# The last sequence of an audio tower is taken in two halves of tokens, and its last output blocks together

## The diff under test

`halves(b)` is 2 for the last sequence and 1 for the others. For the last sequence every step from the shift on takes a half of the tokens (two blocks): first attention goes through all pairs of heads with the first 256 queries, each unit taking two blocks of keys in the two halves of a bank, then again with the other 256 queries; shift, context, sums, layer norms 2 to 4, Gelu, gate, late attention, router's hidden layer and the first two expert layers come in two parts. The router's choice stays in one part. In the last sequence the causal logits are taken in six parts, ScalarE does their ReLU and GpSimd masks the four diagonal blocks (before, VectorE did both in one operation). The last layer of the last sequence's experts opens all four output blocks at once, in the banks that attention has left, and goes through them pair of experts by pair of experts. All five tables are new, for all sequences. Warm steps of sequences 2 and 3 go from 18 + 6 + 6 + 14 + 9 products to 7 + 10 + 4 + 4. The core of the diff (the step functions not shown only take `tokens_of(b, k)` or `blocks_of(b, k)` in place of the whole):

```diff
...
-scores@3.13 e1@0.0 av@1 gate@2 y@2.0 scores@3.14 y@2.1 scores@3.15 ctx@3.13 ctx@3.14 ctx@3.15 y@2.2 e1@0.1 vo@3.0
-sums@3.0 y@2.3 vo@3.1 e1@0.2 vo@3.2 xt4@1 vo@3.3 e2@0.0 e2@0.2 rh@1 e1@1.0 o@0.0 e1@1.1 o@0.1 rl@1 xt2@3 o@0.2 hid@3
-warm@2.18 e2@1.0 o@0.3 warm@2.6 gate@3 y@3.0 xt3@2 y@3.1 zl@2 y@3.2 y@3.3 vl@2 e1@1.2 lg@2.0 lg@2.1 lg@2.2 lg@2.3 e2@1.2 av@2
-warm@2.6 xt3@3 o@1.0 zl@3 vl@3 o@1.1 o@1.2 lg@3.0 xt4@2 lg@3.1 lg@3.2 rh@2 o@1.3 lg@3.3 rl@2 e1@2.0 e1@2.1 av@3 e1@2.2
-e2@2.0 e2@2.2 warm@2.14 o@2.0 xt4@3 o@2.1 rh@3 o@2.2 e1@3.0 e1@3.1 rl@3 e1@3.2 o@2.3 e2@3.0 e2@3.2 warm@2.9 o@3.0 o@3.1
-o@3.2 o@3.3 osum@3.1
...
+scores@3.11 lg@1.2 hid@2.0 lg@1.3 scores@3.12 max@3.15 ctx@3.10 ctx@3.11 shift@3.7 av@1.0 sums@3.0 scores@3.13 vo@3.0
+gate@2.0 y@2.0 vo@3.1 scores@3.14 ctx@3.12 ctx@3.13 scores@3.15 y@2.1 ctx@3.14 ctx@3.15 y@2.2 e1@0.1 vo@3.2 sums@3.1
+y@2.3 vo@3.3 e1@0.2 xt4@1.0 e2@0.0 e2@0.2 rh@1.0 xt2@3.0 o@0.0 rl@1 xt2@3.1 o@0.1 hid@3.0 o@0.2 warm@2.7 hid@3.1
+e1@1.0 e1@1.1 gate@3.0 o@0.3 xt3@2.0 y@3.0 y@3.1 e1@1.2 gate@3.1 e2@1.0 zl@2.0 y@3.2 y@3.3 e2@1.2 lg@2.0 lg@2.1 lg@2.2
+vl@2.0 xt3@3.0 lg@2.3 o@1.0 o@1.1 av@2.0 xt3@3.1 zl@3.0 o@1.2 lg@3.0 zl@3.1 warm@2.10 vl@3.0 lg@3.1 lg@3.2 lg@3.3
+lg@3.4 lg@3.5 o@1.3 xt4@2.0 av@3.0 vl@3.1 rh@2.0 e1@2.0 e1@2.1 rl@2 e1@2.2 e2@2.0 e2@2.2 av@3.1 xt4@3.0 warm@2.4
+rh@3.0 e1@3.0 e1@3.1 e1@3.2 o@2.0 o@2.1 xt4@3.1 warm@2.4 rh@3.1 e1@3.3 e1@3.4 o@2.2 e1@3.5 o@2.3 e2@3.0 e2@3.2 rl@3
+e2@3.3 e2@3.5 ol@3.0 ol@3.1 ol@3.2 osum@3.1
 """
...
-centre4@3 route_end@2 parts4@3 o@2.0 o@2.1 o@2.2 rl@3 o@2.3 route@3 route_end@3 o@3.0 o@3.1 o_last@3
...
+moments4@3.1 centre4@3.1 route_end@2 parts4@3.1 o@2.0 o@2.1 o@2.2 o@2.3 rl@3 route@3 route_end@3 o@3.0 o@3.1 o_last@3
...
-e2@2.0 e2@2.1 e2@2.2 xt4@3 rh@3 e1@3.0 e1@3.1 e1@3.2 router_exp@3 e2@3.0 e2@3.1 e2@3.2 second_exp@3 out@3.1 store_last@3
...
+e2@2.1 e2@2.2 second_exp@2 xt4@3.0 rh@3.0 e1@3.0 e1@3.1 e1@3.2 xt4@3.1 rh@3.1 e1@3.3 e1@3.4 e1@3.5 e2@3.0 e2@3.1
+e2@3.2 router_exp@3 e2@3.3 second_exp@3 e2@3.4 e2@3.5 out@3.1 store_last@3
...
+def halves(b):
+    return 2 if b == LAST else 1
+def blocks_of(b, k):
+    n = NB // halves(b)
+    return range(k * n, (k + 1) * n)
+def part_of(b, n):
+    return n // (NB // halves(b))
+def tokens_of(b, k):
+    mine = blocks_of(b, k)
+    return slice(mine[0] * P, (mine[-1] + 1) * P)
+def logit_parts(b):
+    found = []
+    for half in range(halves(b)):
+        end = tokens_of(b, half).stop
+        found += [(n, max(n * P, tokens_of(b, half).start), end) for n in range(end // P)]
+    return found
...
+def unit_of(b, m):
+    if b == LAST:
+        half, rest = divmod(m, BLOCKS // 2)
+        return half, *divmod(rest, NB // 2)
+    return (0, *divmod(m, NB))
...
+            def move_shift(b, k):
+
+                half, p = pair_of(b, k)
+                sp.wait_ge(shift_in.sem, shift_in.at(b, k))
                 if b == 0:
                     sp.wait_ge(stacks_cleared, 1)
-                sp.dma_start(q_shift[0:D + 1:D, p, :], shift_rows[:]).then_inc(shift_moved.sem, 16)
+                n = 2 * NB // halves(b)
+                sp.dma_start(q_shift[0:D + 1:D, p, tokens_of(b, half)], shift_rows[n * half:n * (half + 1), :]).then_inc(shift_moved.sem, 16)
...
+            def mask(b, k):
+
+                n, begin, _ = logit_parts(b)[k]
+                pool.wait_ge(logits_in.sem, logits_in.at(b, k))
+                mine = att_t[:, n, begin:begin + P]
+                g.affine_select(out=mine, in_=mine, compare_op=ALU.is_ge, fill=0.0, base=0, pattern=[[1, P]],
+                                channel_multiplier=-1).then_inc(logits_masked.sem, 1)
+
...
+            def logits_relu(b, k):
+
+                act.wait_ge(logits_ready.sem, logits_ready.at(b, k))
+                if k == 0:
+
+                    act.wait_ge(late_contexts.sem, late_contexts.at(b - 1))
+                n, begin, end = logit_parts(b)[k]
+                a.activation(att_t[:, n, begin:end], bank("lg", b, k)[:, 0:end - begin], ACT.Relu).then_inc(logits_in.sem, 1)
+
...
                     pe.wait_ge(probs_ready.sem, probs_ready.at(b, m - 1))
-                for n, (k_, q) in enumerate(((k_twice, q_both), (k_one, q_shift))):
-                    for s in range(2):
-                        last = t_.matmul(s_bank[s], k_[half(s), p, columns(j)], q[half(s), p, :],
-                                         start=n == 0, stop=n == 1, skip_group_check=True)
+                mine, n_keys = tokens_of(b, half_), halves(b)
+                for i in range(n_keys):
+                    to = slice(i * 512 // n_keys, (i + 1) * 512 // n_keys)
+                    for n, (k_, q) in enumerate(((k_twice, q_both), (k_one, q_shift))):
+                        for s in range(2):
+                            last = t_.matmul(s_bank[s][:, to], k_[half(s), p, columns(n_keys * j + i)], q[half(s), p, mine],
+                                             start=n == 0, stop=n == 1, skip_group_check=True)
                 last.then_inc(scores_ready.sem, 1)
...
+            def last_bank(b, k):
+                return (m_pair[:, 0, :], m_pair[:, 1, :], s_bank[0], c_bank)[k]
...
+            def third_layer_last(b, p):
+
+                if p == 0:
+                    pe.wait_ge(max_ready.sem, max_ready.at(b, BLOCKS - 1))
+                    pe.wait_ge(probs_ready.sem, probs_ready.at(b, BLOCKS - 1))
+                    pe.wait_ge(contexts_in.sem, contexts_in.at(b, halves(b) * PAIRS - 1))
+                    for n in range(NB):
+                        t_.matmul(last_bank(b, n)[:, 0:E1 * D], ones_rows[:], bias_rows[:, R_3:R_G], start=True, stop=False,
+                                  skip_group_check=True)
+                pe.wait_ge(layer2_in.sem, layer2_in.at(b, EP * (halves(b) - 1) + p))
+                for n in range(NB):
+                    last = product(last_bank(b, n)[:, columns(p)], [(e2_t[:, p, columns(n)],
+                                                                     e3_crossed[:] if p == CROSSED else e3_w[:, p, :])], start=False)
+                    if p == EP - 1:
+                        last.then_inc(experts1_ready.sem, 1)
+
...
-                t_.matmul(c_bank[:, 0:D], id32[:], h3[b % 2][:, k], start=True, stop=False, skip_group_check=True)
+                pe.wait_ge(contexts_in.sem, contexts_in.at(b, halves(b) * PAIRS - 1))
+                pe.wait_ge(h3_ready.sem, h3_ready.at(b, halves(b) - 1))
+                t_.matmul(s_bank[1][:, 0:D], id32[:], h3[b % 2][:, k], start=True, stop=False, skip_group_check=True)
                 pe.wait_ge(experts1_in.sem, experts1_in.at(b, k))
                 for e in range(E1):
-                    last = t_.matmul(c_bank[:, 0:D], id32[:], o_tmp[k % 2][:, e, :], start=False, stop=e == E1 - 1,
+                    last = t_.matmul(s_bank[1][:, 0:D], id32[:], o_tmp[k % 2][:, e, :], start=False, stop=e == E1 - 1,
                                      skip_group_check=True)
                 last.then_inc(last_summed.sem, 1)
```

More of the change, by code:

```diff
@@ L19 @@
 import struct
+from functools import partial
 from contextlib import ExitStack
@@ L94 @@
 PE_STEPS = """
[L95 to L114, removed]
@@ new lines @@
+xq@1 warm@0.33 xt1@0 conv@1 warm@0.15 z@0.0 z@0.1 warm@0.4 z@0.2 max@0.0 max@0.1 warm@1.11 z@0.3 warm@1.6 max@0.2
+turn_wo@0 warm@1.10 max@0.3 warm@1.14 max@0.4 warm@1.14 shift@0.0 xq@2 warm@1.8 max@0.5 warm@1.2 fold_model@0
+warm@1.12 max@0.6 scores@0.0 max@0.7 scores@0.1 ctx@0.0 scores@0.2 ctx@0.1 shift@0.1 max@0.8 scores@0.3 ctx@0.2
+turn_weight_peaks@0 xt1@1 max@0.9 scores@0.4 ctx@0.3 max@0.10 scores@0.5 z@1.0 max@0.11 spread_weights@0 scores@0.6
+ctx@0.4 ctx@0.5 shift@0.2 scores@0.7 max@0.12 z@1.1 z@1.2 z@1.3 max@0.13 scores@0.8 ctx@0.6 max@0.14 scores@0.9
@@ new lines @@
+ctx@0.7 max@0.15 scores@0.10 ctx@0.8 max@1.0 shift@0.3 ctx@0.9 max@1.1 scores@0.11 ctx@0.10 max@1.2 scores@0.12
+ctx@0.11 max@1.3 scores@0.13 ctx@0.12 shift@1.0 max@1.4 scores@0.14 ctx@0.13 max@1.5 scores@0.15 ctx@0.14 max@1.6
+scores@1.0 ctx@0.15 max@1.7 scores@1.1 ctx@1.0 max@1.8 scores@1.2 shift@1.1 sums@0.0 vo@0.0 vo@0.1 scores@1.3 max@1.9
+vo@0.2 scores@1.4 max@1.10 vo@0.3 scores@1.5 max@1.11 ctx@1.1 ctx@1.2 ctx@1.3 scores@1.6 shift@1.2 conv@2 ctx@1.4
+max@1.12 scores@1.7 ctx@1.5 ctx@1.6 scores@1.8 max@1.13 xt2@0.0 ctx@1.7 scores@1.9 hid@0.0 ctx@1.8 max@1.14
@@ new lines @@
+scores@1.10 xt1@2 ctx@1.9 max@1.15 xq@3 z@2.0 z@2.1 gate@0.0 y@0.0 y@0.1 y@0.2 ctx@1.10 shift@1.3 scores@1.11 max@2.0
+y@0.3 max@2.1 scores@1.12 ctx@1.11 max@2.2 scores@1.13 ctx@1.12 max@2.3 scores@1.14 ctx@1.13 shift@2.0 z@2.2 z@2.3
+max@2.4 scores@1.15 ctx@1.14 max@2.5 scores@2.0 ctx@1.15 max@2.6 scores@2.1 vo@1.0 vo@1.1 sums@1.0 max@2.7 scores@2.2
+ctx@2.0 ctx@2.1 scores@2.3 max@2.8 xt3@0.0 shift@2.1 vo@1.2 zl@0.0 max@2.9 vo@1.3 conv@3 scores@2.4 max@2.10 ctx@2.2
+ctx@2.3 scores@2.5 max@2.11 ctx@2.4 scores@2.6 lg@0.0 shift@2.2 ctx@2.5 scores@2.7 max@2.12 ctx@2.6 scores@2.8 ctx@2.7
@@ new lines @@
```

(86 more changed lines are left out.)

376 lines of the change are left out of this document (221 added, 155 removed).

## The computation

```python
h = conv(sign(x), sign(kernel)) ; batch norm          # 510 tokens x 64 a sequence
n = layernorm(h)
h = h + sum over 8 heads: softmax(n Q K n) n VO
n = layernorm(h)
H = gelu(n W1 + b1) ; p = softmax(H Wg + bg)
h = h + p[argmax] * (H Wd[argmax] + bd[argmax])       # 8 experts, all computed
n = layernorm(h)
h = h + (relu(causal(n Wq (n Wk))) / row) (n Wv) Wo
n = layernorm(h)
h = h + top-2 of 6 experts of three layers, softmax weights, router relu(n R1 + b) R2 + b
```

## The kernel as it stood

| | |
|---|---|
| time, 3 runs | 270.71 us (270.65 to 270.94) |
| the profiled execution | 270.79 us, span of its slowest core 269.1 us (cores 267.2 to 269.1) |
| TensorE (PE) busy | 253.9 us, 94% |
| VectorE (DVE) busy | 215.7 us, 80% |
| ScalarE (ACT) busy | 153.3 us, 57% |
| GpSimd (POOL) busy | 134.9 us, 50% |
| chain that ended last | PE 61%, DVE 20%, issue 6%, ACT 5%, POOL 5% |

### Profiler output for the unedited kernel

The page is one execution under the profiler, slowest core; times in us unless marked ns, Lnnn a source line. Parts: engine busy times, 40 slices in busy tenths (PEclk is TensorE's granted clock), DMA queues, the critical chain, the costliest instruction groups (busy, mean ns, idle before and its releaser), DMA issues.

```text
span 269.1 us, 5454 instructions; the slowest of 8 cores (267.2 to 269.1 us)
## 1 busy us (share of the span) xinstructions
PE 253.9 (94%) x1872; PEld 124.3 (46%) x1878; DVE 215.7 (80%) x555; ACT 153.3 (57%) x216; POOL 134.9 (50%) x258
## 2 busy tenths in 40 slices
PE   6999899999999999999999999999999979889995
PEld 6866132223523422542363235433546654557665
DVE  5899877666879788879978888884878888997754
ACT  3062578777459749467896365758732582234450
POOL 4439304899860385473303757320178615555552
PEclk9999799999999999999999999999999999999998
DMA  5924500322200130220031022000000000001010
GB/s 115 281 74 117 117 3 2 72 51 60 60 3 0 45 78 1 62 59 2 2 76 41 14 50 60 3 0 4 0 1 5 0 0 2 19 1 22 0 22 19
DMA packets 12040, 10.37 MB, mean 39 GB/s; under 512 B 4398, under 2 KB 11246, under 8 KB 11886
## 3 DMA queue, kind: packets, MB, share of 16 engines
q1 hardware_dynamic: 11410, 9.71, 14.9%
q10 hardware_dynamic: 604, 0.33, 0.6%
HBM read 3.12 MB, written 0.52 MB: 14 GB/s over the span
## 4 chain that ended last, share of the span: by engine, by line
PE 61%; DVE 20%; issue 6%; ACT 5%; POOL 5%; DMA 2%; SPq 1%; DVEq 0%; ACTq 0%
PE g_bank L1435 24%; PE c_bank L1628 18%; PE s_bank L1612 10%; PE m_bank L1435 5%; DVE shift L1219 3%; DMA x_in<-x 2%; DVE shift_wide L1219 2%; DVE part_sum L1247 2%; DVE ln_stats L1149 1%; ACT hid L939 1%; POOL ln_r L767 1%; POOL vo_tmp L791 1%; ACT probs L918 1%; ACT e_t L993 1%; ACT L939 1%
## 5 line engine op out<-in xcount | busy, mean ns | idle before, releaser
L918 ACT ACTIVATE probs<-s_bank,exp_scale 128x1024 f32<-128x1024 f32 x64 | 71.2, 1112 | 36.6 <-PE s_bank L1612 34.3
L1219 DVE TENSOR_REDUCE shift<-m_bank 128x2 f16<-128x1020 f32 x60 | 73.1, 1219 | 20.0 <-PE m_bank L1435 19.3
L1628 PE MATMUL c_bank<-probs,xn 128*64 128x512 f32 (+1 forms) x256 | 65.8, 617 | 0.0
L785 POOL TENSOR_TENSOR z_all<-z_whole,z_all 128x512 f16<-128x512 f32 x16 | 18.7, 1183 | 37.4 <-ACT z_whole L883 37.4
L791 POOL TENSOR_TENSOR y_tmp<-y_tmp 128x256 f32<-128x256 f32 x14 | 10.5, 748 | 40.0 <-DVE y_tmp L1294 39.9
L767 POOL TENSOR_TENSOR ln_r<-ln_var,minus_half 128x4 f32<-128x4 f32 x16 | 17.0, 1063 | 22.0 <-DVE ln_var L1154 21.9
L1628 PEld LDWEIGHTS c_bank<-probs,xn 128*64 128x64 f32 (+1 forms) x256 | 14.6, 136 | 28.3 <-issue 26.3
L1612 PE MATMUL s_bank<-q_both,k_twice 64*128 64x512 f16 x128 | 25.1, 388 | 0.5 <-ACT probs L918 0.3
L1612 PE MATMUL s_bank<-q_shift,k_one 64*128 64x512 f16 x128 | 24.8, 383 | 0.0
L1435 PE MATMUL m_bank<-k_twice,q_both 64*128 64x510 f16 x112 | 21.6, 381 | 0.4 <-DVE shift L1219 0.3
L845 ACT ACTIVATE xt<-g_bank 128x512 f16<-128x512 f16 (+1 forms) x16 | 11.2, 703 | 13.0 <-PE g_bank L1531 10.3
(11 more groups left out here) (259 smaller groups left out, 513.3 us busy)
## 6 DMA issues: line engine op xcount, KB each, us to landing
q_both<-z_all SPq DMA_DIRECT2D x16, 128.0 KB, 2.4
k_twice<-z_all SPq DMA_DIRECT2D x15, 128.0 KB, 2.4
wide<-wide_pack SPq DMA_DIRECT2D x1, 1164.0 KB
x_in<-x SPq DMA_DIRECT2D x4, 256.0 KB, 6.8
q_shift<-z_all SPq DMA_DIRECT2D x16, 64.0 KB, 2.1
k_one<-z_all SPq DMA_DIRECT2D x15, 64.0 KB, 2.0
w_raw<-lin_pack SPq DMA_DIRECT2D x1, 400.0 KB
out<-out_sb SPq DMA_DIRECT2D x3, 96.0 KB
```

Of the source, the lines that this page charges most:

```text
L785: g.tensor_tensor(z_all[:, k, 1, :], z_whole[k % 2][:], z_all[:, k, 0, :], ALU.subtract).then_inc(heads_lo_in.sem, 1)
L918: a.activation(probs[m % PROBS][:], s_pair[:], ACT.Exp, scale=exp_scale[:, of:of + 1]).then_inc(probs_ready.sem, 1)
L1219: v.tensor_reduce(to, max_banks(b, m)[:, :, 0:T], axis=AX, op=ALU.max, negate=True).then_inc(max_ready.sem, 1)
L1628: last = t_.matmul(c_bank[s * D:(s + 1) * D, :], xn1[b % 2][0:keys, j, :], probs[q % PROBS][0:keys, s, :], start=j == 0, stop=j == NB - 1, ...
```

## A guess before measuring

TensorE was taken as full until about 200 us, then the last sequence alone sets the pace, with VectorE limiting the overlap. Sum: 270.7 - 3.0 - 2.6 + 1.1 + 0.8 = 267.0 us, range 264.0 to 270.3 us.

## On the chip

Change in run time: +0.66%.

The kernel with the change takes 272.46 us (median of 4 runs, 271.89 to 272.84), the kernel before 270.68 us on the same chip. The ratio is 1.0066 with a 95% interval of [1.0053, 1.0079]: slower by 0.66%, or 1.8 us. That lies above the range that was predicted. Executions in which the cores of one die had a much lower clock (some 304 us in all) are left out of every median. The profiled execution took 272.55 us.

The account below looks back on a forecast made before the run.

Parts of the forecast that it names:

- The overlap: After 200 us, products of one half run during the other's layer norm, Gelu or gate: a third of 8.9 us, about 3.0 us.
- The last output blocks together: At the end, four blocks open at once: 2.6 us less behind the last ReLU, two gatings ahead of the sums cost 1.1.
- The routing and the additional halves: Routing moved close to the end, plus additional halves of ReLU, shift and context copies: cost perhaps 0.8 us.
- VectorE as the limit: From 200 us, VectorE, busy 49.43 of 60 us, limits the overlap: relieved of four masked ReLUs, small operations doubled.
- The way to the other side: Doubled small operations and shift transfers add some 3 us of waits, late routing voids the end's gain: 272 us; slower 0.13.

## Review

### Why the prediction was wrong

**The main cause.** The change made the kernel 1.8 us slower (272.46 us against 270.68) because the halves of the last sequence gave TensorE nothing back after the last context product of first attention (the tail), while work was moved ahead of it, into a stretch in which TensorE was full: the tail starts 1.9 us later and is 0.3 us shorter. In the tail, TensorE's waits and filling products came to 15.0 us before and 15.2 us after (medians of the cores): the filling fell from 3.0 to 1.4 us and the waits rose from 12.0 to 13.9. The overlap of two halves gives something back, but the halves cost about as much. A half takes 0.66 to 0.72 of the whole in an expert's ReLU on ScalarE, in the layer norm's power on GpSimd and in its scaling on VectorE (454 of 684 ns, 703 of 1018 ns, 304 of 420 ns), and each lies in a chain that TensorE waits for.

The Trainium skill, VectorE: DVE Perf Modes, in the section "The TRN2 errata", says that an operation of VectorE or ScalarE that reads SBUF pays a fixed extra cost per instruction, so that many small tiles pay it many times. The trace agrees: a VectorE operation of 128 elements a partition takes 304 ns and the same of 256 takes 420.

**The overlap, expected to give 3.0 us: this step failed.** It took a third of all idle and filling time (8.9 us from 200 to 260 us) as returned. That stretch's idle and filling time was 8.5 us with the change, and over the whole tail it rose by 0.2 us. The forecast named VectorE's doubled operations as a limit but gave them no term in its sum. Their price shows in the kernel before with only VectorE's operations of the last sequence in halves, one behind the other: 277.34 us against 270.84, of which TensorE's lower clock is a part, at least 3.4 us without it. A return shows in the changed kernel with the late stages (from layer norm 3 to the second expert layer) whole again: 277.4 us, 4.9 us slower than with the change, of which 1.8 us show on cores that kept the full clock. A price and a return of some microseconds each came out near zero.

**What was moved ahead, not in the sum at all.** Two of the four output blocks of first attention, 1.8 us of products, now run before the last context products. TensorE is busy there for 59.5 of 60 us before and 59.3 after (140 to 200 us), so these products put the tail off: on the median core it starts at 199.2 us in place of 197.3. The tail should be 1.8 us shorter in exchange, and is 0.3 us shorter (67.3 against 67.6 us). The products that are used fell by 1.0 us and not by 1.8, mostly since the second expert layer takes 2.6 us of products in two halves and 1.9 whole; filling and waits together rose by 0.2, and the last product starts 0.5 us later behind the first of its step.

**The last output blocks together, expected to give 1.5 us net: this step failed too.** It said that only a quarter of the blocks' work, 0.9 us, would stand behind the last ReLU. With this part put alone into the kernel before, the time was 270.53 us against 270.84 (ratio 0.9991 [0.998, 1.0003]). The four blocks are 3.5 us of TensorE's work in either order, TensorE is free for them only 0.4 us earlier than before, and the chain of sums starts 0.24 us earlier. Opened together they wait less, but the time between the second layer's products and the last ReLU is too short to hold the three quarters that were to go there. In the whole change the last ReLU does start only 2.6 us ahead of the chain of sums (263.34 and 265.95 us) in place of 4.3 (260.35 and 264.69), about what the forecast said. It is no gain, for the ReLU itself comes 3.0 us later: TensorE works on the blocks for 3.5 us without a wait, and they end last whichever way they are ordered.

**The routing and the additional halves, taken at 0.8 us: not shown by itself.** The routing cost nothing at the end, its weights are ready 0.6 us before the first gating. No run had the additional halves of ReLU, shift and context copies alone; an expert's ReLU on ScalarE takes 0.9 us in two halves and 0.7 whole.

**VectorE as the limit: half right.** With the ReLU of the causal logits back on VectorE the kernel takes 274.03 us, 1.6 us more than with the change, so work on VectorE in the chain counts. But with about 2.7 us of small operations left out of its second halves it takes 271.79 us, only 0.7 us less. With half the additions of GpSimd left out (34.50 to 19.34 us busy from 200 to 260 us) it takes 271.42 us, 1.0 us less; with both, 271.61 us. So neither VectorE's nor GpSimd's amount of work sets this stretch. That the length of the chain does is argued from this and not shown, since no run relieved TensorE, or ScalarE alone.

**The way to the other side: the time was right, the mechanism partly.** It said 272 us, from doubled small operations and from the transfer of the shift, with nothing won at the end. The waits came, 1.9 us more of them in the tail (12.0 to 13.9) where it feared some 3, and the end gave nothing, though not because the routing was late. The shift did nothing that shows: TensorE is busy for 59.28 us from 140 to 200 us, 59.52 before, and the tail starts later by little more than the moved blocks (1.9 against 1.8 us). That its 272 us lie so near the 272.46 measured is in part luck: it left out the moved blocks, it left out that less filling pays for most of the waits, and its own parts (270.7 us and 3 us of waits, with nothing won) add up to 273.7. All slower outcomes together had 13 in 100, because the overlap was taken from idle time and not from what stands in the chain.

**Not settled.** No run had the new order of sequences 0 to 2 alone, or the attention's output blocks put back alone. How the 1.8 us divide between the order and the fixed costs is therefore argued from the two traces and not shown. What the traces say: ahead of the tail, the time from each of TensorE's products to the next (medians of the cores) rose by 1.8 us at the output blocks and by 0.7 at the second score products of first attention, and fell by 0.6 at all others together. So the new order as such cost nothing that shows there.
